# Attention steps in rounds of nine instead of eight, with the last unsplit head shared between both paths

**Trace summary.** How to read it: one execution, slowest core, us unless ns; L and a number is a source line. 1 busy time by engine, 2 the same in 40 slices (tenths; PEclk the granted TensorE clock), 3 DMA queues, 4 the chain that set the end, 5 groups by cost and what they waited for, 6 DMA issues and landing times.

```text
span 1542.3 us, 43464 instructions
## 1 busy us (share of the span) xinstructions
PE 1494.9 (97%) x19290; PEld 990.3 (64%) x19290; DVE 1344.9 (87%) x1152; ACT 1136.8 (74%) x1337; POOL 26.8 (2%) x45
## 2 busy tenths in 40 slices
PE   8999899999999999999999999999999889989998
PEld 6676466666666666666666666666666578766776
DVE  3857999999999999999999999999999977675666
ACT  3455699999999999999999999999999551052111
POOL 1100400000000000000000000000000000000000
PEclk9999899999999999999999999999999899999999
DMA  9747230000000000000000000000000130500001
GB/s 358 273 149 221 57 79 2 2 2 2 2 2 2 2 2 2 2 2 2 2 2 2 2 2 2 2 2 2 2 2 2 59 120 1 146 19 1 0 1 55
DMA packets 38903, 61.42 MB, mean 40 GB/s; under 512 B 3330, under 2 KB 14658, under 8 KB 38466
## 3 DMA queue, kind: packets, MB, share of 16 engines
q1 hardware_dynamic: 38724, 58.71, 11.7%
HBM read 51.27 MB, written 2.10 MB: 35 GB/s over the span
## 4 chain that ended last, share of the span: by engine, by line
PE 91%; DVE 6%; DMA 1%; issue 1%; ACT 1%; SPq 0%; DVEq 0%; ACTq 0%
PE psum L1442 29%; PE psum L1486 28%; PE psum L1235 14%; PE psum L1458 8%; PE psum L1263 3%; PE psum L1276 3%; PE psum L1624 1%; PE psum L1626 1%; DVE late_parts L769 1%; PE psum L1625 1%; DMA resid<-in_x_dram 1%; DMA arena<-in_ctx_dram 1%; DVE arena L758 0%; ACT arena L603 0%; DVE arena L1118 0%
## 5 line engine op out<-in xcount | busy, mean ns | idle before, releaser
L1019 DVE TENSOR_TENSOR arena<-arena 128x2048 bf16<-128x2048 f32 (+1 forms) x512 | 1005.7, 2023 | 30.7 <-ACT arena L603 28.7
L603 ACT ACTIVATE arena<-psum 128x1024 f32<-128x1024 f32 x1024 | 965.2, 1027 | 66.3 <-PE psum L1442 65.8
L1486 PEld LDWEIGHTS psum<-arena 128*128 128x128 bf16 x14336 | 549.4, 98 | 228.4 <-DVE arena L1019 42.5
L1442 PE MATMUL psum<-arena 98*128 98x512 f16 x2048 | 613.9, 381 | 4.8 <-ACT arena L603 3.1
L1486 PE MATMUL psum<-arena 128*128 128x65 f16 x14336 | 585.5, 194 | 1.7 <-DVE arena L1019 1.6
L1235 PE MATMUL psum<-late_parts 128*128 128x512 f32 x864 | 205.5, 395 | 3.6 <-DVE late_parts L769 2.9
L1442 PEld LDWEIGHTS psum<-arena 98*128 98x128 f16 x2048 | 130.9, 98 | 117.7 <-ACT arena L603 112.9
L1235 PEld LDWEIGHTS psum<-late_parts 128*128 128x128 f32 x864 | 162.6, 190 | 38.8 <-DVE late_parts L769 2.5
L1458 PE MATMUL psum<-arena,resid 128*33 128x512 f32 x496 | 131.4, 608 | 0.0
L786 DVE COPY arena<-psum 128x1024 f32<-128x1024 f32 x32 | 39.1, 1222 | 54.5 <-PE psum L1263 54.3
L720 ACT ACTIVATE arena<-psum 128x512 f32<-128x512 f32 x16 | 9.5, 598 | 97.3 <-PE psum L1235 97.3
(11 more groups left out here) (181 smaller groups left out, 665.1 us busy)
## 6 DMA issues: line engine op xcount, KB each, us to landing
arena<-in_ctx_dram SPq DMA_DIRECT2D x32, 1024.0 KB, 7.6
arena<-in_L_attn_w_qkv_dram SPq DMA_DIRECT2D x3, 1024.0 KB, 7.4
resid<-in_x_dram SPq DMA_DIRECT2D x4, 512.0 KB, 9.5
arena<-arena SPq DMA_DIRECT2D x8, 256.0 KB, 4.4
resid<-in_x_dram SPq DMA_DIRECT2D x2, 1024.0 KB, 6.7
arena<-in_L_ffn_Wu_dram SPq DMA_DIRECT2D x8, 256.0 KB, 5.0
arena<-in_L_ffn_Wv_dram SPq DMA_DIRECT2D x8, 256.0 KB, 5.0
arena<-in_L_ffn_Wo_dram SPq DMA_DIRECT2D x2, 1024.0 KB, 8.0
```

What stands on the lines that cost most here:

```text
L603: nc.scalar.activation(prob[:, g % NP], psum[:, sl:sl + 2, :].rearrange("p a n -> p (a n)"), ACT.Exp, scale=SCALE).then_inc(s["exp_done"], 1)
L1019: nc.vector.tensor_tensor(prob_lo[:, first:first + size].rearrange("p a n -> p (a n)"), both, hi, ALU.subtract)\
L1442: last = nc.tensor.matmul(psum[:, 2 * (g % 2) + a, :], kparts[0:3 * DH + 2, first:first + P], qparts[0:3 * DH + 2, b * H + h, :], start=Tr ...
L1486: mm = nc.tensor.matmul(psum[:, 4 + n % 2, t * OC:(t + 1) * OC], lhs, v, start=step == 0 and a == 0 and t == 0 and part == 0, stop=False, ...
```

**Starting point.**

- time, median of 3 runs: 1541.08 us (1540.52 to 1541.66)
- the profiled execution: 1544.37 us, span 1542.3 us
- TensorE matmuls, busy: 1494.9 us, 97%
- VectorE, busy: 1344.9 us, 87%
- ScalarE, busy: 1136.8 us, 74%
- mean granted TensorE clock: 0.987
- chain that ended last: PE 91%, DVE 6%, DMA 1%, issue 1%, ACT 1%
- low parts on VectorE (L1019): 1005.7 us busy in 512 instructions, idle before them 30.7
- exponentials on ScalarE (L603): 965.2 us busy in 1024 instructions, idle before them 66.3
- weight loads of the split values (L1486): 549.4 us busy, 42.5 of their idle time ended by the low parts

**Reference program.**

```python
qh = (q @ w_q).reshape(B, L, N_HEAD, D_HEAD).transpose(0, 2, 1, 3)     # B 2, L 512, 16 heads of 32
kvp = c @ w_kv                                                          # c: 8192 context rows
k, v = (kvp[..., :D_HEAD], kvp[..., D_HEAD:])
attn_score = jnp.einsum('bhid,bjd->bhij', qh, k) / np.sqrt(D_HEAD)
attn_prob = jax.nn.softmax(attn_score, axis=-1)
out = jnp.einsum('bhij,bjd->bhid', attn_prob, v)
...
return out @ w_concat
```

**Modification.** A round has nine steps, so that one step in nine is whole. Each batch has 512 steps in 57 rounds: 56 of nine and a last one of eight. There are 57 whole steps in a batch (64 before), 114 in all (128 before), and 910 split ones (896 before). Head 15 of a batch is whole in 32 of them; the other 25 go to head 14, whose remaining 7 steps are split. The whole share of head 14 is folded on top of the split sums in their bank. The eight split steps of a round use eight places, the whole step has a place of its own for each batch; the lead of the scores goes from five steps to six. VectorE's low parts come as four instructions of two steps each in a round of nine (one and three in the short rounds), written out for every round instead of a hardware loop. The diff without its blank lines:

```diff
--- before.py
+++ after.py
@@ -38,8 +38,8 @@
     KT = M // P
     UNITS = B * H
     STEPS = KT // 2
-    NP = 8
-    LEAD = 5
+    NP = 9
+    LEAD = 6
     SCALE = float(DH) ** -0.5
     CONSTS = 2 + 3 + 9 + E + 3
     OC = 2 * DH + 1
@@ -47,8 +47,13 @@
     BOX = DH + H
-    SPLIT = H - H // NP
-    ROUNDS = B * H * STEPS // NP
+    BATCH_STEPS = H * STEPS
+    ROUNDS = -(-BATCH_STEPS // NP)
+    WHOLE_HEAD, MIXED = H - 1, H - 2
+    MIXED_FROM = ROUNDS - STEPS
+    SPLIT = H - 1
+    ALL_STEPS = B * BATCH_STEPS
     RESID_TILES = 124
     ONE, LOW = DH, DH + 1
@@ -148,8 +153,10 @@
         key_high, key_low = region(56, [PB * N_BANK], F16), region(112.25, [PB * N_BANK], F16)
         qparts = region(32, [UNITS, L], F16)
-        prob = region(64, [NP, 2 * N_BANK])
-        prob_lo = region(160.25, [NP, 2 * N_BANK], BF16)
+        prob = region(64, [NP - 1, 2 * N_BANK])
+        prob_lo = region(160.25, [NP - 1, 2 * N_BANK], BF16)
+        prob_whole = [region(139.5, [2 * N_BANK]), region(156, [2 * N_BANK])]
         v_sb = region(96, [B * KT, OC], F16)
         sums = region(112.25, [UNITS, LT, OC])
@@ -272,17 +279,32 @@
         def step_at(g):
-            r, j = divmod(g, NP)
-            b, rb = divmod(r, ROUNDS // B)
+            b, gb = divmod(g, BATCH_STEPS)
+            r, j = divmod(gb, NP)
             if j == 0:
-                w, step = divmod(rb, STEPS)
-                return b, SPLIT + w, step, b * (H - SPLIT) + w
-            h, step = divmod(rb * (NP - 1) + j - 1, STEPS)
-            return b, h, step, b * SPLIT + h
-        ALL_STEPS = ROUNDS * NP
-        last_step_of = {step_at(g)[:2]: g for g in range(ALL_STEPS)}
+                h, step = (WHOLE_HEAD, r) if r < STEPS else (MIXED, r - STEPS)
+                return b, j, h, step, None
+            h, step = divmod(r * (NP - 1) + j - 1, STEPS)
+            if h == MIXED:
+                step += MIXED_FROM
+            return b, j, h, step, b * SPLIT + h
+        def place_of(g):
+            b, gb = divmod(g, BATCH_STEPS)
+            j = gb % NP
+            return prob[:, j - 1] if j else prob_whole[b]
+        def used_by(g):
+            gb = g % BATCH_STEPS
+            return g - NP if g < BATCH_STEPS or gb >= NP else g - (BATCH_STEPS - (ROUNDS - 1) * NP)
+        last_split, last_whole = {}, {}
+        for g in range(ALL_STEPS):
+            b, j, h, _, _ = step_at(g)
+            (last_split if j else last_whole)[b, h] = g
+        LATE_PARTS = 4
         BOUND_AT = 2
         BOUND_BANK = (7, 3)
@@ -383,7 +405,7 @@
             load(gate_sb[:], gate_w.rearrange("(c p) e -> p c e", p=P), s["bias_loaded"])
-            sp.wait_ge(s["prob_slot_free"], last_step_of[B - 1, H - 1] + 1 + NP)
+            sp.wait_ge(s["prob_slot_free"], last_whole[B - 1, MIXED] + 1 + NP)
             for b in range(B):
                 load(resid[:, b * LT:(b + 1) * LT], x_dram[:, b * LT:(b + 1) * LT], s[f"x_loaded{b}"])
             sp.wait_ge(s["heads_ready"], TT)
@@ -598,52 +620,61 @@
             def exponentials(g):
                 act.wait_ge(s["scores_ready"], g + 1)
-                act.wait_ge(s["prob_slot_free"], g + 1)
+                act.wait_ge(s["prob_slot_free"], used_by(g) + 1 + NP)
                 sl = 2 * (g % 2)
-                nc.scalar.activation(prob[:, g % NP], psum[:, sl:sl + 2, :].rearrange("p a n -> p (a n)"),
+                nc.scalar.activation(place_of(g), psum[:, sl:sl + 2, :].rearrange("p a n -> p (a n)"),
                                      ACT.Exp, scale=SCALE).then_inc(s["exp_done"], 1)
             def copy_sums(b, h):
-                act.wait_ge(s["prob_slot_free"], last_step_of[b, h] + 1 + NP)
+                if (b, h) == (0, 0):
+                    act.wait_ge(s["late_key_lo"], LATE_PARTS)
+                    act.wait_ge(s["keys_loaded1"], 16 * 6)
+                if (b, h) == (1, 0):
+                    act.wait_ge(s["qparts_loaded1"], 16 * 12)
+                    act.wait_ge(s["box_loaded1"], 32)
+                if h == MIXED:
+                    act.wait_ge(s["whole_folded"], 2 * b + 2)
+                else:
+                    act.wait_ge(s["prob_slot_free"], last_split[b, h] + 1 + NP)
                 nc.scalar.copy(sums[:, b * H + h].rearrange("p t c -> p (t c)"),
                                psum[:, 4 + (b * SPLIT + h) % 2, 0:LT * OC]).then_inc(s["out_slot_free"], 1)
             def read_whole(b, h):
-                act.wait_ge(s["prob_slot_free"], last_step_of[b, h] + 1 + NP)
-                if (b, h) == (0, SPLIT):
-                    act.wait_ge(s["late_key_lo"], 4)
+                act.wait_ge(s["prob_slot_free"], last_whole[b, h] + 1 + NP)
+                if (b, h) == (0, WHOLE_HEAD):
+                    act.wait_ge(s["late_key_lo"], LATE_PARTS)
                 nc.scalar.copy(whole_out[0:3 * DH + 1], psum[0:3 * DH + 1, 6 + h % 2, :]).then_inc(s["whole_read"], 1)
-            def copy_whole(b, h):
-                act.wait_ge(s["whole_folded"], b * (H - SPLIT) + h - SPLIT + 1)
-                nc.scalar.copy(sums[:, b * H + h].rearrange("p t c -> p (t c)"), psum[:, 6 + h % 2, 0:LT * OC])\
-                    .then_inc(s["whole_slot_free"], 1)
+            def copy_whole(b):
+                act.wait_ge(s["whole_folded"], 2 * b + 1)
+                nc.scalar.copy(sums[:, b * H + WHOLE_HEAD].rearrange("p t c -> p (t c)"),
+                               psum[:, 6 + WHOLE_HEAD % 2, 0:LT * OC]).then_inc(s["whole_slot_free"], 1)
             for g in range(ALL_STEPS):
                 exponentials(g)
-                for (b, h), last in last_step_of.items():
-                    if h < SPLIT and g == last + NP:
-                        if (b, h) == (0, 0):
-                            act.wait_ge(s["keys_loaded1"], 16 * 6)
-                        if (b, h) == (1, 0):
-                            act.wait_ge(s["qparts_loaded1"], 16 * 12)
-                            act.wait_ge(s["box_loaded1"], 32)
-                        copy_sums(b, h)
-                    if h >= SPLIT and g == min(last + NP, ALL_STEPS - 1):
-                        read_whole(b, h)
-                    if h >= SPLIT and g == last + 2 * NP:
-                        copy_whole(b, h)
+                for b in range(B):
+                    for h in range(MIXED):
+                        if g == last_split[b, h] + NP:
+                            copy_sums(b, h)
+                    if g == last_whole[b, WHOLE_HEAD] + NP:
+                        read_whole(b, WHOLE_HEAD)
+                    if g == last_whole[b, WHOLE_HEAD] + 2 * NP:
+                        copy_whole(b)
+                    if g == min(last_whole[b, MIXED] + NP, ALL_STEPS - 1):
+                        read_whole(b, MIXED)
+                    if g == last_whole[b, MIXED] + 2 * NP:
+                        copy_sums(b, MIXED)
             act.wait_ge(s["wc_loaded"], 16)
             nc.scalar.copy(wc_hi, wc_sb).then_inc(s["wc_high"], 1)
-            copy_whole(B - 1, H - 1)
-            copy_sums(B - 1, SPLIT - 1)
+            copy_sums(B - 1, MIXED - 1)
+            copy_sums(B - 1, MIXED)
             for i in range(TT):
                 act.wait_ge(s["concat_tp"], i + 1)
@@ -1010,14 +1041,20 @@
-            with dve.Fori(0, ROUNDS) as i:
-                for first, size in ((1, 1), (2, 2), (4, 2), (6, 2)):
-                    dve.wait_ge(s["exp_done"], i * NP + (first + size + 2))
-                    both = prob[:, first:first + size].rearrange("p a n -> p (a n)")
+            def low_parts(before, groups):
+                for first, size in groups:
+                    dve.wait_ge(s["exp_done"], before + (first + size + 2))
+                    both = prob[:, first - 1:first - 1 + size].rearrange("p a n -> p (a n)")
                     hi = both.bitcast(BF16).rearrange("p (n two) -> p n two", two=2)[:, :, 1]
-                    nc.vector.tensor_tensor(prob_lo[:, first:first + size].rearrange("p a n -> p (a n)"), both, hi, ALU.subtract)\
-                        .then_inc(s["lo_ready"], 1)
+                    nc.vector.tensor_tensor(prob_lo[:, first - 1:first - 1 + size].rearrange("p a n -> p (a n)"), both, hi,
+                                            ALU.subtract).then_inc(s["lo_ready"], 1)
+            for b in range(B):
+                for i in range(ROUNDS - 1):
+                    low_parts(i * NP + b * BATCH_STEPS, ((1, 2), (3, 2), (5, 2), (7, 2)))
+                low_parts(b * BATCH_STEPS + (ROUNDS - 1) * NP, ((1, 1), (2, 2), (4, 2), (6, 2)))
             dve.wait_ge(s["wc_high"], 1)
             low_part(wc_lo, wc_sb, wc_hi).then_inc(s["wc_split"], 1)
             def split_heads(t):
@@ -1031,7 +1068,7 @@
             dve.wait_ge(s["out_slot_free"], B * SPLIT + 2)
-            dve.wait_ge(s["whole_slot_free"], B * (H - SPLIT) + 2)
+            dve.wait_ge(s["whole_slot_free"], B)
             for b in range(B):
                 dve.wait_ge(s[f"x_loaded{b}"], 48)
             for b in range(B):
@@ -1425,12 +1462,10 @@
```

(46 more changed lines are left out.)

**Predicted.** VectorE was taken as the bound, level with the others: 8.95 us where nine steps took 9.00, 6 us over 114 rounds, plus 2 to 3 us from the lead and hidden copies; likeliest 1533 us, range 1523 to 1543.

**After the run.** New time over old: 0.9956, so close to no change.

The changed kernel takes 1535.74 us (1534.24 to 1536.18, 6 runs); the kernel before, run beside it, 1542.06 us (1540.52 to 1544.01, 6 runs). The ratio is 0.9956, with a 95% interval of 0.9943 to 0.9969: 6.3 us faster. The profiled execution took 1536.17 us, with a span of 1534.1 us and a mean granted clock of 0.985.

A forecast was written before the change was run, and what follows sets the result against it.

The forecast's parts named there:

- the first term: TensorE in the attention: 14 fewer unsplit steps, (1.51 - 0.93) x 14 = 8 us.
- VectorE as the bound: Attention rounds of nine: four doubles at 2.24 us each, 8.95 us on VectorE, level with the other engines.
- The 8.96 us that the prediction had for ScalarE: ScalarE's round of nine: exponentials 9 x 0.943 = 8.5 us plus a wait of about 0.47.
- the 9.00 us for nine steps of before: Attention before the change: the time nine steps took, set against VectorE's 8.95 us a round.
- the sum for the steady rounds: Attention: 8.95 us a round where nine steps took 9.00, 6 us over 114 rounds.
- The copies of sums: ScalarE: some of about 30 copies, 0.37 us each, hide behind VectorE's backlog; with shorter TensorE waits 2 to 3 us.
- The lead of six: Attention: low parts get one more step, so TensorE waits less for them; with hidden copies 2 to 3 us.
- The loop: VectorE's low parts: writing the loop out priced at nothing, since VectorE shows no gap that ScalarE does not explain.
- The way to slower: VectorE keeps its 0.2 us bubble per round: 9.15 us a round, 17 us more, about 1558 us; chance of slower 0.14.

**Why the prediction was right, and where its reasons were not.**

The forecast was 1533 us, in a range of 1523 to 1543, and faster. 1535.74 us was measured, against 1542.06 before.

**The main cause: TensorE's own time.** Fourteen steps with unsplit probabilities, 1.51 us each, became split steps of 0.92 us: 14 x 0.59 = 8.3 us. Both lengths are medians from start to start, and the same in both traces. The attention is shorter by 8.6 us (1043.5 to 1034.9), and its steps, added up, account for that: 8.3 us from the fourteen steps, and 3.9 from the seventh step of each round of eight, which waited for low parts before (0.952 us, 0.923 without the wait) and has no counterpart now; against that 1.8 us more beside the copies of sums, 1.1 in the first rounds of the two batches and 0.6 in small items. The prediction had the first term, 8 us.

Two runs on one chip bear on it. Rounds of eight with the old number of unsplit steps, but with the lead of six and with VectorE's loop written out, took 1544.49 us beside 1544.02 for the kernel before; the changed kernel with the loop put back took 1535.80. Between these two the loop and the number of unsplit steps differ, with the rounds of nine and the shared head that come with it, and the loop does nothing. Their attentions lie 8.1 us apart (1042.9 and 1034.7). That this is so near 8.3 is in part luck: the folds of finished unsplit heads, dearer by 2.8 us in the first, and the copies and first rounds, dearer by about as much in the second, cancel.

**The step that failed: VectorE as the bound.** The prediction took 2.24 us for a low part of two steps, busy time over count in a stretch of the profile, so 8.95 us for the four of a round, and put the gain at 9.00 - 8.95 = 0.05 us a round. The starts of these instructions lie 2.202 us apart where they follow one another at once, since the shown 2.286 us of each overlap with the next; four take 8.81 us. TensorE needs more, 8.91 us a round (the prediction's own sum for it was 8.93), and stays the bound: its split steps run at 0.925 us without a gap, and the chain of work that ended last, between 600 and 699 us, runs over TensorE's lines for 96% and not over VectorE's. The 8.96 us that the prediction had for ScalarE held a wait of 0.47 us for TensorE's scores, which is no work of ScalarE's own. On the other side the 9.00 us for nine steps of before were too low: the rows behind them hold three split steps and not the seventh one with its wait; the median round gives 9.02. So the gain is 0.10 us a round and not 0.05, and the sum for the steady rounds should have been about 12 us and not 6. (The stage that the prediction put at about 1036 us takes 1043.5; no sum used it.) The Trainium skill (Perfetto Trace Analysis, Optimizing Scalar/DVE Operations) says that a VectorE operation on SBUF costs about 60 ns beside its data, that the shown latency holds about twice that, and that the second half overlaps with the next instruction. The trace agrees on the overlap but not on its size: 2.286 us shown, 2.202 from start to start, so 84 ns hidden and not 60.

**The copies of sums did not hide.** The prediction gave 2 to 3 us to shorter waits for low parts and to copies that VectorE's backlog would cover, together. The copies came out the other way. In the changed kernel's timeline:

```profile
655.71 0.37 ACT L642 COPY arena<-psum 128x260 f32<-128x260 f32 x1
...
656.00 0.59 PE L1477 MATMUL psum<-arena 98*128 98x512 f16 x2
656.43 0.66 PE L1526 MATMUL psum<-arena 128*128 128x65 f16 x16
657.07 0.61 PE L1477 MATMUL psum<-arena 98*128 98x512 f16 x2
```

The step beside the copy takes 1.07 us in place of 0.92, so a copy costs TensorE 0.15 of its 0.37 us. A split head of 32 steps now fills four rounds exactly, so its copy falls at the same place of a round each time, and 25 of the 28 copies inside the attention cost this much. Before, the place moved, with seven split steps in a round: 12 of 27 copies cost 0.15 us, 12 cost 0.01, and three lay at folds. The cheap ones fall beside the unsplit step; in the trace of before:

```profile
666.89 0.37 ACT L609 COPY arena<-psum 128x260 f32<-128x260 f32 x1
...
667.18 0.60 PE L1442 MATMUL psum<-arena 98*128 98x512 f16 x2
...
668.69 0.60 PE L1442 MATMUL psum<-arena 98*128 98x512 f16 x2
669.34 1.02 ACT L603 ACTIVATE arena<-psum 128x1024 f32<-128x1024 f32 x1 [0.23 <-PE psum L1442]
```

The unsplit step takes its 1.51 us all the same, and ScalarE then waits 0.23 us for scores where it waits 0.50 without a copy: the copy lies in that wait. So this term was 1.8 us of loss. No run moved the copies of the changed kernel to the unsplit step.

**Not in the prediction: the reloaded x.** The load of x starts when the last unsplit step is done, eight steps from the end, in both kernels. After the change VectorE stood 3.60 us for it before the head sums, 1.29 before: the attention ended sooner after the issue (5.3 us against 6.1 to the end of the last values), and the data took longer (the later of the two transfers landed after 9.4 us against 7.8). That gave back 2.3 us. With the wait moved to the first use of x the kernel took 1532.79 us, 3.0 us less. The two parts come from different edits: in rounds of eight with a lead of six the end came 5.2 us after the issue and the data after 8.1; in rounds of nine with a lead of five 6.0 and 9.2. So the sooner end comes with the longer lead, and the slower transfer with the rounds of nine (9.2 to 9.4 us in all four traces of them). Why they slow it is open.

**The lead of six: a condition.** The prediction expected that TensorE would wait less for low parts. It did: the 3.9 us of the seventh steps are gone. In rounds of eight the longer lead brought nothing all the same (1544.49 us, as told), as the scores behind a fold waited longer there. Without it the change is a loss: rounds of nine with a lead of five took 1562.72 us. A low part of two steps takes longer than TensorE takes for two split steps (2.20 us against 2 x 0.92), so VectorE falls behind by 0.36 us at each of the four pairs and catches up only in the unsplit step. With a lead of five TensorE caught up with the last pair in each round and waited (1.20 us for that step, 0.92 otherwise); the lead of six covers the lag.

**The loop, right.** Priced at nothing; with the loop put back 1535.80 us, the same.

**The way to slower did not come.** It had VectorE keep an idle time of 0.2 us a round on top of its low parts. That idle time was no cost of its own but what was left while TensorE set the pace; with more work in the round VectorE filled it (in the four rounds from 623 to 659 us it is idle once, for 0.27 us).

The result came near the forecast because errors cancelled: the steady rounds gave about 12 us and not 6, while the copies took 1.8 and first rounds and small items another 1.7. That leaves 8.6 in the attention, where the prediction had 8 to 9 in all. Then the wait for x took 2.3 back, which nobody had counted.

**What to carry to other kernels.**

When two engines stand within two per cent of each other, take the cost of an instruction from the distance of starts in a run of them without waits, not from its shown length or from busy time over count: here 2.202 us in place of 2.24 or 2.286 decided which engine was taken for the bound. Moving work onto an engine that then runs nearly full can pay in full only if the lead covers its lag within a round; beside the kernel before on one chip, the changed kernel (its loop put back) gained 8 us with a lead of six and lost 19 with five. A small task of another engine costs nothing where that engine waits anyway: a copy of sums cost 0.01 us beside the unsplit step and 0.15 elsewhere, so look at where a new round length puts it. A run that turns one knob of the old kernel can add a wait of its own, as the longer lead did at the folds: add up its steps before calling the knob worthless. And look at what starts at a fixed number of steps before the end of the stage: a longer lead leaves less to do behind it.

**What the runs showed that was not expected.**

Long waits can cost little. The weight loads stood 42.5 us for low parts over the run of before, and the steps behind them grew by 3.9 us together: the weight loads of a step start about 0.2 us ahead of its matmuls, and most of their waiting lay under matmuls that were still running. The matmuls' own idle time that was put down to the low parts, 1.6 us, says too little; what such a wait costs is read from one start to the next.
